# A fused audio-tower layer on one core: first turn rebuilt around the query placements, work moved ahead of three waits, last turn's loads and scatters reordered

### Which function is being tuned?

```python
def reference(x, ...):                       # x is (8, 750, 256), float32
    # 32-tap causal decay filter over time, then two linear maps; 751 rows per batch
    s = causal_filter(pad(x), decay_w)
    h = (s @ Wv.T + bv * sum(decay_w)) @ Wo.T + bo
    # attention over a window of 64 rows, 16 heads of 16
    qkv = layernorm(h) @ W_qkv
    h = h + softmax(q @ k.T * 0.25 + window_mask) @ v @ W_out
    # mixture of 8 experts, the best 2 per row
    xt = layernorm(h)
    gate = top2(softmax(xt @ router_w.T))
    a = silu(g) * u                          # g, u = split(xt @ w_in + b_in)
    return h + sum_e gate_e * (a_e @ w_out_e + b_out_e)
```

### Which lines change?

- Setup: the band matrix comes ready from the host instead of being built through DRAM; x of batch 0 is loaded first, on the sync queue; the mixed weights are computed behind the first filter, in another bank; the filter of batch 1 leaves the setup.
- First turn: the filter of batch 1 stands behind the value products; six max-score fills stand ahead of the h products; queries 0 are placed before keys 1; the last twelve max-score fills go in two to a step; the next load of x waits for the last placement.
- Each turn: two value products stand ahead of the output projection, routing stands behind the first third of the h products, and the second transpose of the maxima stands behind the first scores. The window mask of step 3 is a matmul instead of a ScalarE copy.
- Last turn: ranks at step 3 instead of 5; the second scatter of a row follows its own first one; the output weights of the experts load earlier and no longer wait for their input weights; the first tile rows load ahead of the clearing of slots.

```diff
-MASK_SET = (3, 4, 5, 6, 7, 8, 9, 11)
+MASK_SET = (4, 5, 6, 7, 8, 9, 11)
+FIRST_FILL_AT = {STEPS + m: (EARLY_FILLS + 2 * m, EARLY_FILLS + 2 * m + 1) for m in range(STEPS)}
+LAST_RANK_AT = 3
-WEIGHTS_AT = 6
+WEIGHTS_AT = 5
...
 # sync
+            sp.dma_start(x_sb[:, 0:NT - 1, :],
+                         x[0, 0:(NT - 1) * P, :].rearrange("(i p) d -> p i d", p=P)).then_inc(first_x_in, 16)
+            sp.dma_start(band[:, :], band_rows).then_inc(band_in, 16)
...
                 place_keys(0)
-                place_keys(1)
-                place_queries(0)
-                place_queries(1)
+                if not has_tail:
+                    place_queries(0)
+                    place_keys(1)
+                    place_queries(1)
...
+            sp.wait_ge(dve_copied, dve_has(B - 1, "lists", 0))
+            wait_scattered(sp, B - 1)
+            for t in range(RING_ROWS):
+                load(t)
+            sp.wait_ge(h2_saved, (B - 1) * 32)
+            save_h2(B)
             sp.wait_ge(rest_numbered, 2)
...
 # gpsimd
                     pool.wait_ge(conv_done, t + 2)
+                    if not has_tail:
+                        pool.wait_ge(q_placed[CHUNKS - 1], N_PLACE)
                     load_x(t + 2)
+                if has_head and not has_next:
+                    pool.wait_ge(dve_copied, dve_has(t, "proj", 2))
+                    pool.wait_ge(q_placed[CHUNKS - 1], B * N_PLACE)
+                    pool.dma_start(shared["w_out"], w_out_t.rearrange("(c p) e n -> p c e n", p=P)).then_inc(w_out_loaded, 16)
...
+                if has_tail and not has_next:
+                    for i in range(NT):
+                        pool.wait_ge(scattered_0[i], t * 16)
+                        pool.tensor_copy(xn2[:, i, D:D + 1], best[:, i, 1:2]).then_inc(last_gates, 1)
+                        pool.wait_ge(last_gates, i + 1)
+                        scatter_row(1, i)
...
 # tensor
-            pe.wait_ge(weights_in, 32)
...
                     transposed("attn_t", attn_rows)
+                    for i in range(2):
+                        project_values(i)
                     row_products(t, "proj", attn_t, "attn_t", wout_sb)
                 if has_head:
-                    for i in range(NT):
+                    for i in range(2 if has_tail else 0, NT):
                         project_values(i)
-                if has_next and has_tail:
+                if has_next:
                     filtered(t + 1)
+                if not has_tail:
+                    pe.wait_ge(max_consts, 2)
+                    for f in range(STEPS):
+                        block_scores(f)
...
-                    row_products(t + 1, "h", st, "filtered", mix_w, conv_done, (lambda: turn_logits(t)) if has_tail else None)
+                    row_products(t + 1, "h", st, "filtered", mix_w, conv_done,
+                                 (lambda: route_rows(t)) if has_tail else (lambda: maxima_back(0)),
+                                 (lambda: turn_logits(t)) if has_tail else None)
...
-                for f in range(0 if has_next else 5, EARLY_FILLS):
+                for f in range((0 if has_tail else STEPS) if has_next else 5, EARLY_FILLS):
                     block_scores(f)
-                    if f == STEPS + 2:
+                    if has_tail and f == STEPS + 1:
                         maxima_back(0)
-                maxima_back(1)
...
                         scores(m)
+                    if m == 0:
+                        maxima_back(1)
...
             filtered(0)
+            mixed_weights()
+            pe.wait_ge(mix_ready, 1)
             row_products(0, "h", st, "filtered", mix_w, conv_done)
-            filtered(1)
```

More of the change, by code:

```diff
@@ L55 @@
 UNITS = SCORES // 2
-MASK_SET = (3, 4, 5, 6, 7, 8, 9, 11)
+MASK_SET = (4, 5, 6, 7, 8, 9, 11)
 EARLY_FILLS = 2 * STEPS
-FILL_AT = {m: EARLY_FILLS + m for m in range(2 * STEPS)}
+FILL_AT = {m: (EARLY_FILLS + m,) for m in range(2 * STEPS)}
+FIRST_FILL_AT = {STEPS + m: (EARLY_FILLS + 2 * m, EARLY_FILLS + 2 * m + 1) for m in range(STEPS)}
 MAXIMA_AT = {7: 2, 13: 3}
+FIRST_MAXIMA_AT = {9: 2, 12: 3}
 OUT_AT = {10: 0, 12: 1, 14: 2, 22: 3, 24: 4}
@@ L102, with fills_at, rank_at, maxima_at @@
 LATE_TRANSPOSE = 57
+def fills_at(t, m):
+    return (FIRST_FILL_AT if t == 0 else FILL_AT).get(m, ())
+def rank_at(t):
+    return LAST_RANK_AT if t == B - 1 else RANK_AT
+def maxima_at(t):
+    return FIRST_MAXIMA_AT if t == 0 else MAXIMA_AT
 def chunk_of(m):
@@ L113, in act_fills @@
 def act_fills():
-    fills = [(b, "filtered", k) for b in range(2) for k in range(3)] + [(0, "xn_t", k) for k in range(3)]
+    fills = [(0, "filtered", k) for k in range(3)] + [(0, "xn_t", k) for k in range(3)]
     for t in range(B + 1):
@@ L120, in act_fills @@
             fills += [(t, "value", k) for k in range(3)]
-        if 0 < t and t + 1 < B:
+        if t + 1 < B:
             fills += [(t + 1, "filtered", k) for k in range(3)]
@@ L125, in act_fills @@
         if t < B:
-            fills += [(t, "maxima", g) for g in range(2)]
+            fills.append((t, "maxima", 0))
             for m in range(SCORES):
                 fills.append((t, "scores", m))
-                if m in MAXIMA_AT:
-                    fills.append((t, "maxima", MAXIMA_AT[m]))
+                if m == 0:
+                    fills.append((t, "maxima", 1))
+                if m in maxima_at(t):
+                    fills.append((t, "maxima", maxima_at(t)[m]))
                 if t + 1 < B and m in TURN_AT:
@@ L147, in dve_fills @@
             fills += [(t, "proj", k) for k in range(3)]
+        if t == 0:
+            fills += [(t, "max", f) for f in range(STEPS)]
         if t + 1 < B:
@@ L150, in dve_fills @@
         if t < B:
-            fills += [(t, "max", f) for f in range(EARLY_FILLS)]
+            fills += [(t, "max", f) for f in range(STEPS if t == 0 else 0, EARLY_FILLS)]
             for m in range(SCORES + 2):
-                if m in FILL_AT:
-                    fills.append((t, "max", FILL_AT[m]))
+                fills += [(t, "max", f) for f in fills_at(t, m)]
                 if m in OUT_AT:
                     fills.append((t, "out", OUT_AT[m]))
-                if t > 0 and m == RANK_AT:
+                if t > 0 and m == rank_at(t):
                     fills.append((t, "rank", 0))
@@ L334, in layer @@
         x_in = sem("x_in")
+        first_x_in = sem("first_x_in")
         conv_done = sem("conv_done")
@@ L356, in layer @@
         slots_ready = sem("slots_ready")
-        scattered = [sem("scattered_0"), sem("scattered_1")]
+        scattered_0 = [sem(f"scattered_0_{i}") for i in range(NT)]
+        scattered_1 = sem("scattered_1")
+        last_gates = sem("last_gates")
         second_gates = sem("second_gates")
@@ L432, in layer, with wait_scattered @@
         N_SCATTER = NT * 16
+        def wait_scattered(eng, n):
+            for i in range(NT):
+                eng.wait_ge(scattered_0[i], n * 16)
+            eng.wait_ge(scattered_1, n * N_SCATTER)
         def expert_of(eng, t):
@@ L516, in turn @@
                 sp.dma_start(v_b[0:W, 1:NT, :, :], v_a[W:P, 0:NT - 1, :, :]).then_inc(v_shifted, 16)
+                if not has_tail:
+                    place_maxima(0)
+                    place_queries(2)
+                    place_maxima(1)
+                    place_queries(3)
+                    place_maxima(2)
+                    place_maxima(3)
+                    return
                 if has_next:
@@ L528, in _, with load, clear_end @@
                 turn(t)
+            def load(t):
+                sp.dma_start(rows[:, ring(t), :], x_slots[bass.ds(row_of(sp, t), P), :]).then_inc(rows_in[ring(t)], 16)
+            def clear_end(e):
+                at = sp.value_load(end_row[0:1, e:e + 1], min_val=e * REGION, max_val=e * REGION + ROWS)
+                sp.dma_start(x_slots[bass.ds(at, P), :], rest_rows[:, :]).then_inc(ends_cleared, 16)
+            sp.wait_ge(dve_copied, dve_has(B - 1, "lists", 0))
[4 more added lines that the diff above has]
+            save_h2(B)
             sp.wait_ge(rest_numbered, 2)
@@ L537, in _ @@
                          rest_rows[:, 0:D].unsqueeze(1).to_broadcast([P, MORE + 1, D])).then_inc(ends_cleared, 16)
-            def load(t):
-                sp.dma_start(rows[:, ring(t), :], x_slots[bass.ds(row_of(sp, t), P), :]).then_inc(rows_in[ring(t)], 16)
-            def clear_end(e):
-                at = sp.value_load(end_row[0:1, e:e + 1], min_val=e * REGION, max_val=e * REGION + ROWS)
-                sp.dma_start(x_slots[bass.ds(at, P), :], rest_rows[:, :]).then_inc(ends_cleared, 16)
-            sp.wait_ge(dve_copied, dve_has(B - 1, "lists", 0))
-            for k in range(K):
-                sp.wait_ge(scattered[k], (B - 1) * N_SCATTER)
-            for t in range(RING_ROWS):
-                load(t)
-            sp.wait_ge(h2_saved, (B - 1) * 32)
-            save_h2(B)
             sp.sem_inc(tiles_added, 1)
@@ L563, in _ @@
```

(122 more changed lines are left out.)

65 lines of the change are left out of this document (26 added, 39 removed).

### What did one profiled run look like?

The page is one execution under the profiler, slowest core; times in us unless marked ns, Lnnn a source line. Parts: engine busy times, 40 slices in busy tenths (PEclk is TensorE's granted clock), DMA queues, the critical chain, the costliest instruction groups (busy, mean ns, idle before and its releaser), DMA issues. The chain is left out here.

```text
span 1026.8 us, 23403 instructions
## 1 busy us (share of the span) xinstructions
PE 953.7 (93%) x8232; PEld 775.6 (76%) x8232; DVE 590.8 (58%) x1581; ACT 418.0 (41%) x798; POOL 309.5 (30%) x276
## 2 busy tenths in 40 slices
PE   5989999999999999999999999978999999999885
PEld 4778778878878878878878877866677777787673
DVE  3333538547646646735744755764666777666553
ACT  5413533443533542552552452462344333344331
POOL 6200010400500401311220230240554566755434
PEclk9955999999999999999999999998999999999987
DMA  4470084175166156247238218684555557655443
GB/s 134 115 131 2 10 191 83 61 164 113 65 131 145 55 120 149 58 120 159 57 86 167 53 54 163 201 301 154 88 89 84 93 98 150 117 94 87 80 82 47
DMA packets 136592, 111.74 MB, mean 109 GB/s; under 512 B 86536, under 2 KB 123144, under 8 KB 135968
## 3 DMA queue, kind: packets, MB, share of 16 engines
q1 hardware_dynamic: 112720, 67.02, 30.0%
q0 software_dynamic: 21584, 37.45, 18.4%
q10 hardware_dynamic: 2176, 5.78, 1.5%
HBM read 30.73 MB, written 35.20 MB: 64 GB/s over the span
## 5 line engine op out<-in xcount | busy, mean ns | idle before, releaser
L733 POOL DMA_INDIRECT out<-y,rows x101 | 157.5, 1560 | 157.7 <-DVE y L1286 99.6
L1151 DVE TENSOR_REDUCE neg_max<-dve_bank 128x4 f32<-128x512 f32 x192 | 128.4, 691 | 61.9 <-PE dve_bank L1559 60.8
L673 POOL DMA_INDIRECT x_slots<-xn,slot_now x96 | 97.3, 1014 | 203.2 <-DVE slot_now L1054 176.2
L808 ACT ACTIVATE probs<-act_bank 128x512 f32<-128x512 f32 x192 | 114.6, 597 | 106.6 <-PE act_bank L1582 102.8
L1559 PE MATMUL dve_bank<-k_stack,q_stack 127*128 127x128 f32 x768 | 148.9, 332 | 0.0
L1582 PE MATMUL act_bank<-q_stack,k_stack 128*128 128x128 f32 x768 | 140.6, 307 | 0.9 <-ACT act_bank L816 0.9
L1711 PE MATMUL act_bank<-w_in_parts,rows_high 128*128 x404 | 136.4, 418 | 4.7 <-issue 4.5
L1559 PEld LDWEIGHTS dve_bank<-k_stack,q_stack 127*128 127x128 f32 x768 | 129.6, 213 | 7.7
L1582 PEld LDWEIGHTS act_bank<-q_stack,k_stack 128*128 128x128 f32 x768 | 117.2, 201 | 5.0 <-ACT max_t L821 1.0
L1731 PE MATMUL dve_bank<-x_h_xn,prod_t 128*128 x404 | 107.2, 388 | 1.0 <-DVE y L1286 1.0
L906 ACT COPY prod_t<-dve_bank 128x256 f32<-128x256 f32 x101 | 37.7, 373 | 141.8 <-PE dve_bank L1721 141.8
(11 more groups left out here) (209 smaller groups left out, 1495.9 us busy)
## 6 DMA issues: line engine op xcount, KB each, us to landing
k_stack<-k_split SPq DMA_DIRECT2D x64, 288.0 KB, 4.9
q_stack<-q_split SPq DMA_DIRECT2D x256, 72.0 KB, 2.8
rows<-x_slots SPq DMA_DIRECT2D x101, 129.0 KB, 2.5
x_h_xn<-in_x POOLq DMA_DIRECT2D x8, 640.0 KB, 5.8
out<-attn_rows SPq DMA_DIRECT2D x8, 640.0 KB
v_b<-v_a SPq DMA_DIRECT2D x8, 408.0 KB, 6.1
w_in_staged<-in_w_in_t ACTq DMA_DIRECT2D x2, 1536.0 KB, 9.4
v_b<-v_a SPq DMA_DIRECT2D x8, 340.0 KB, 7.3
```

Of the source, the lines that this page charges most:

```text
L673: pool.indirect_dma_start(out=x_slots, out_offset=bass.IndirectOffsetOnAxis(ap=slot_now[:, k, i:i + 1], axis=0), in_=xn2[:, i, :], in_offs ...
L733: pool.indirect_dma_start(out=out, out_offset=bass.IndirectOffsetOnAxis(ap=rows[:, ring(t), D + 1:D + 2].bitcast(mybir.dt.uint32), axis=0) ...
L808: act.activation(probs[:, m % 3, :, :], bank.rearrange("p (h q) -> p h q", h=HC), ACT.Exp).then_inc(act_copied, 1)
L1151: dve.tensor_reduce(neg_max[:, g, j * PAIRS:(j + 1) * PAIRS], bank.rearrange("p (a k) -> p a k", a=PAIRS), AX.X, ALU.max, negate=True).the ...
```

### How long did it take before?

| what | value |
|---|---|
| time, median of 3 runs | 1027.35 us (1027.17 to 1042.93) |
| profiled execution | 1028.54 us, span 1026.8 us |
| PE busy | 953.7 us (93%) |
| PE weight load busy | 775.6 us (76%) |
| DVE, ACT, POOL busy | 590.8, 418.0, 309.5 us |
| mean granted TensorE clock | 0.959 of full speed |

### What happened to the run time?

Run time went down by 3.3%.

The changed kernel takes 992.13 us (median of 5 executions, 988.41 to 1002.25) against 1027.78 us before: a ratio of 0.9667 with a 95% interval of 0.9606 to 0.9729, faster by 3.3%.

A forecast was written before the change was run, and what follows sets the result against it. The prediction took TensorE to bound the kernel, busy for 953.7 of 1026.8 us. Its terms summed as 1027 - 13 (waits) + 1 (mask) - 9 (last turn) - 4 (setup) - 19 (clock) = 983 us, range 969 to 1006.

The forecast's parts named there:

- The clock of the first turn: First turn, at the query-placement wait: ready work keeps full clock, so 48 us at half speed become 24; 19 us counted.
- Setup and query wait: Setup and first turn: normalised rows some 2 us sooner, batch 1's filter fills the 3.6 us wait; about 4 us.
- Three waits of each turn: Nearly every turn: ready products cover waits on row maxima, routing's copy and attention projection's copy; 13 of 15.8 us won.
- The last turn: Last turn: tile rows 8.2 us late; earlier loads, row-by-row second scatters and earlier expert weights win 9 us.
- The way to no gain that was feared: Longer idle before first normalisation lowers the clock up to 110 us, earlier weight load delays last-turn splits; about 1025 us.

### Why the prediction held in direction, and which of its terms missed

The forecast was 983 us in a range of 969 to 1006, a gain of 44 us made of five terms. The kernel took 992.13 us, a gain of 35.7 us. The main cause was the one named: without a wait ahead of the first turn's score work, the clock of TensorE stays at 2.4 GHz there.

- **The clock of the first turn (predicted 19 us): right in mechanism, and near in size.** Before, the granted clock was 0.50 from behind the 3.6 us wait for the query placements, which begins at 52 us, to about 103 us; after, it is 1.00 from 40 to 120 us. The cause was shown by putting a wait back: with one transfer put behind eight others in the changed kernel, so that TensorE stood idle for 4.43 us ahead of the first scores, the kernel took 1017.19 us instead of 992.13, at a clock of 0.50 from 66 to about 107 us. In the traces of the two the first turn grew by 21.8 us, 4.4 of them the wait and 17.4 slower products over some 40 us at half clock. At that rate the 48 us of the kernel before cost about 21 us, an estimate. By the windows, as time at half clock times one half, this low clock would cost 20.5 us, 3 more than the trace shows. The Trainium skill (TensorE: Matmul & The Clock Gate, "Terms") puts the penalty of throttled time at about that time multiplied by one minus the granted share. The trace lies below that rule: four products that take 0.74 us at full clock take 1.31 at half, and not 1.48.
- **Setup and query wait (predicted 4 us): too high.** The 3.6 us wait is gone, but the filter that fills it brings 3.5 us of work into the first turn, which takes up most of what the wait gave. The setup itself is 1.4 us shorter (the first key products start at 29.92 instead of 31.30 us): x lands only at 7.96 us, the normalised rows keep TensorE idle for 4.4 us, and the products behind that run slow (3.13 us for twelve transposes that took 1.50). Setup and first turn together came out 22.0 us shorter in the traced pair (the next turn's first key product starts at 99.21 instead of 121.26 us), where 23 were predicted with the clock. With about 21 of the 22 us estimated for the clock, some 1 us is left for this term.
- **Three waits of each turn (predicted 13 us, less 1 for the mask): right in mechanism, too high in size.** A turn went from 81.1 to 79.65 us, and the six turns between the first and the last became 8.6 us shorter (478.3 us against 486.9), where the three waits make 2.24 us a turn. The step that was mis-sized took a wait's length for its worth. Routing now comes one third of the h products later, so the chain of router steps on VectorE ends later against the score fills, and the third fill waits 0.4 us for a bank. With routing alone put back a turn took 80.11 us and that gap was gone. Two smaller gaps, of 0.2 us ahead of the first scores and 0.1 behind them, and the mask go in the same direction.
- **The last turn (predicted 9 us): wrong.** The step that failed was that loads ahead of the clearing transfers would come in time. With the whole last turn put back as before, the kernel took 993.43 us, 1.3 us more and within the spread. The loads do not wait for the clearing transfers but for the scatters, and the output weights, moved earlier, now load beside those: a scatter lands after 14.6 us (median) instead of 6.7. That the weights are what slows the scatters is argued from this overlap and was not tried alone. The wait for the first tile rows is still 6.1 us where the clock is full up to it (7.0 with the old order). In the profile after, the first tile rows are not waited for, but that is no gain: TensorE, at half clock for some 37 us of that execution's last turn, came late itself, and the execution took 10 us more than the median.
- **The way to no gain that was feared did not come.** The longer idle ahead of the first normalisation (4.4 us) does slow what follows, but the clock is back at 1.00 by about 31 us, early in the key products.

Seen as a whole, about 21 us of clock, 1 of setup and wait, 8.6 of the six turns and 1.3 of the last turn make 32 of the 35.7 us; the rest is not accounted for. The order of work gave some 11 us where 25 were predicted for it, and the time stayed in the range because the largest term, the clock, was sized well.

### What carries over to other kernels?

On a kernel bound by TensorE, read a short wait by the granted clock and the matmul times behind it, not by its length: 4.4 us of idle ahead of the first turn's scores cost 25 us here. When such a wait is filled, look at once for the next wait that the same queue can cause: with the wait for the query placements alone taken out of the kernel before, the clock fell behind the next one, 13 us later, and nothing was gained (1034.61 us). Ready work put in front of a wait moves what stood behind it, and pays only as far as the other engines' chains still end in time; and a load moved earlier must be read against the transfers that it will now run beside.

### What did the runs show of the hardware that was not expected?

- The clock can stay at 0.50 under full load. Behind the wait, TensorE shows as busy for 10.00 of 10 us in window after window at half clock, about 40 us long in the changed kernel with the placement of the first maxima put behind eight others, and 48 us, nearly all of it busy, in the kernel before. In the setup of the changed kernel the clock was back by about 31 us, some 4 us after an idle stretch of the same length (clock 0.94 from 30 to 40 us, 1.00 after).
- How long it stays is not fixed by the program. Behind a wait of 2.5 us for queries placed late in the changed kernel, the clock was back after 10 us in the one trace, and executions of the kernel before ran from 1005.87 us at a mean clock of 0.984 to 1040.02 us at 0.945. Three of the fifteen with a clock on record were at 0.978 or above (1005.87 to 1014.07 us), so against those the change gains much less than against the median. What ends such a stretch stays open.
- The same short wait can be followed by a fall or not. A wait of 1.42 or 1.43 us stands in the last turn of all eight traces. Behind it the clock was low for some 37 us in the profile after, for 38 in the kernel before without its wait at the query placements, for 7 with the last turn put back and for 3.5 in the kernel before; in the other four it stayed at 1.00. No run tried this wait alone.
